# Two Mamba scans: the drives and reads of four groups dealt out anew between VectorE and GpSimd

**Profiler page.** One profiled execution on the slowest core, in us unless ns is written; L12 is line 12 of the kernel. 1 busy time (PEld: TensorE's weight loads), 2 busy tenths in 40 slices (PEclk: granted clock), 3 DMA queues, 4 the chain that ended last, 5 costly groups with the idle time before them and its releaser, 6 DMA issues.

```text
span 142.6 us, 1824 instructions; the slowest of 8 cores (139.3 to 142.6 us)
## 1 busy us (share of the span) xinstructions
PE 112.9 (79%) x559; PEld 64.0 (45%) x564; DVE 99.6 (70%) x270; ACT 85.1 (60%) x191; POOL 39.7 (28%) x69
## 2 busy tenths in 40 slices
PE   6999996997789878496995598099979979875730
PEld 2325772784343466122231196035544755644420
DVE  1403499988735247999669999959824299999661
ACT  3035989999079218999999941404620879890000
POOL 1485000599999610000056000000001000740010
PEclk9999999999999999655559555569999999999996
DMA  3998000000000000000000000000000000000000
GB/s 68 247 314 229 15 0 0 7 0 0 5 0 0 0 0 0 5 0 0 0 0 0 2 2 0 0 0 7 0 0 0 5 0 0 0 0 0 0 0 18
DMA packets 762, 3.29 MB, mean 23 GB/s; under 512 B 112, under 2 KB 176, under 8 KB 624
## 3 DMA queue, kind: packets, MB, share of 16 engines
q1 hardware_dynamic: 752, 3.18, 8.5%
HBM read 3.11 MB, written 0.07 MB: 22 GB/s over the span
## 4 chain that ended last, share of the span: by engine, by line
PE 32%; DVE 24%; ACT 20%; issue 13%; POOL 7%; DVEq 2%; POOLq 0%; ACTq 0%
PE psum L390 8%; POOL state_all L287 6%; DVE top L1045 6%; DVE read_all L1079 3%; ACT decay L772 3%; PE psum L556 3%; PE psum L613 3%; PE psum L577 3%; ACT above L837 3%; PE psum L551 2%; ACT attn L817 2%; ACT L747 2%; PE psum L625 2%; DVE state_all L973 2%; PE psum L409 2%
## 5 line engine op out<-in xcount | busy, mean ns | idle before, releaser
L390 PE MATMUL psum<-zeros 128*128 128x512 bf16 x74 | 23.9, 467 | 4.9 <-DVE top L1045 3.4
L468 PE MATMUL psum<-read_all,table_mid 128*128 128x256 f32 x64 | 16.7, 391 | 4.6 <-DVE read_all L978 4.6
L577 PE MATMUL psum<-above,push 128*128 128x256 bf16 x42 | 14.3, 373 | 7.1 <-ACT above L837 7.0
L837 ACT ACTIVATE above<-attn,neg_top 128x256 bf16<-128x256 f32 x42 | 18.6, 514 | 0.6 <-DVE neg_top L1019 0.6
L287 POOL TENSOR_TENSOR state_all<-dtu,b_copy 128x1024 f32<-128x1024 f32 x4 | 11.4, 2856 | 25.5 <-ACT b_copy L778 25.4
L1045 DVE MAX8 top<-psum 128x8 f32<-128x256 f32 x42 | 15.2, 419 | 2.3 <-PE psum L577 2.3
L973 DVE TENSOR_TENSOR_SCAN state_all<-decay,state_all 128x1024 f32<-128x1024 f32 (+1 forms) x8 | 15.1, 1882 | 1.0 <-POOL state_all L287 0.5
L281 POOL TENSOR_TENSOR gn_rs<-gn_var,neg_half 64x1 f32<-64x1 f32 x4 | 2.2, 552 | 46.7 <-DVE gn_var L940 46.7
L390 PEld LDWEIGHTS psum<-zeros 128*128 128x128 bf16 x78 | 7.8, 111 | 16.1 <-issue 8.0
L772 ACT ACTIVATE decay<-minus_dt,rate 128x255 f32<-128x255 f32 x32 | 14.1, 500 | 1.4 <-DVE minus_dt L967 1.3
L468 PEld LDWEIGHTS psum<-read_all,table_mid 128*128 128x128 f32 x64 | 11.0, 190 | 8.2 <-DVE read_all L978 7.2
(11 more groups left out here) (246 smaller groups left out, 226.6 us busy)
## 6 DMA issues: line engine op xcount, KB each, us to landing
table_late<-in_late SPq DMA_DIRECT2D x1, 1200.0 KB, 11.5
table_mid<-in_mid SPq DMA_DIRECT2D x1, 749.5 KB, 6.8
table_early<-in_early SPq DMA_DIRECT2D x1, 401.0 KB, 4.4
rows<-in_rows SPq DMA_DIRECT2D x1, 352.0 KB, 12.1
rows<-in_rows SPq DMA_DIRECT2D x1, 208.0 KB, 12.2
table_first<-in_first SPq DMA_DIRECT2D x1, 128.5 KB, 2.7
out<-out_sb SPq DMA_DIRECT2D x1, 64.0 KB, 2.0
```

The lines of the kernel that those rows point to most:

```text
L390: pe.matmul(bank(k, P, 512), zeros[:, 0:P], zeros[:], start=True, stop=True)
L468: ins = pe.matmul(bank(MAMBA_BANK["y"]), W["ident"], read[g][:, j, :], start=False, stop=(g == NCH - 1 and j == PER - 1))
L577: ins = pe.matmul(psum[:, SCORE_BANK[h], L * t:L * t + L], push[:], above[:, n % RING, :], start=False, stop=True, skip_group_check=True)
L837: act.activation(above[:, n % RING, :], attn[:, t, :], ACT.Relu, bias=neg_top[:, 1 + r, t:t + 1]).then_inc(AT["above"], 1)
```

**Old kernel.**

- device time, median of 3: 144.47 us (144.39 to 144.71)
- profiled execution: 144.39 us, span of its slowest core 142.6 us
- busy in the span: PE 112.9, DVE 99.6, ACT 85.1, POOL 39.7 us
- 18.88 to 37.50 us (first scan stage): DVE 16.69, ACT 16.49, PE 15.95, POOL 10.45 us busy of 18.62
- 115.77 to 134.50 us (second scan stage): DVE 17.54, PE 14.54, ACT 12.05, POOL 4.72 us busy of 18.73
- combining matmuls of the first stage, start of the first to end of the last: 27.86 to 29.68 us
- granted TensorE clock, share of full: 1.00 in both scan stages, 0.50 to 0.89 between 50 and 100 us

**Reference program.**

```python
def step(hst, ins):
    dt_t, B_t, C_t, u_t = ins
    dA = jnp.exp(dt_t[:, :, None] * A)
    hst = hst * dA + (dt_t * u_t)[:, :, None] * B_t[:, None, :]
    y_t = jnp.einsum('bdn,bn->bd', hst, C_t)
    return (hst, y_t)
...
y = ys.transpose(1, 0, 2) + u * D
y = y * jax.nn.silu(z)
return y @ W_out.T
```

**Modification.** VectorE now drives groups 0, 1 and 2, those of 1 and 2 in place in PSUM; GpSimd drives group 3 alone, from an SBUF copy of its B (two copy instructions of one bank each, as the banks 4 and 7 don't lie side by side). GpSimd also reads group 1, in two halves, from an SBUF copy of its C. TensorE spreads B in the order 0, 1, 3, 2 and C in the order 0, 1, 2, 3, into other banks, and its warming matmuls lie elsewhere. The weight products are made ahead of the first convolution, in place of five warming matmuls, and ScalarE copies them there.

```diff
@@ -35,7 +35,7 @@
 PADW = IMG + 2
 PER = 4
 NCH = NS // PER
-POOL_GROUPS = (2, 3)
+POOL_DRIVEN, POOL_READ = 3, 1
 HALVES = 2
 GN_EPS = LN_EPS = BN_EPS = 1e-5
 LOG_CLIP = math.log(1e-12)
@@ -89,8 +89,11 @@
         def bank(k, rows_=P, cols=L):
             return psum[0:rows_, k, 0:cols]
 
-        def two_banks(k):
-            return psum[:, k:k + 2, :].rearrange("p a (j t) -> p (a j) t", j=2)
+        def two_banks(pair):
+            return psum[:, pair[0]:pair[1] + 1, :].rearrange("p a (j t) -> p (a j) t", j=2)
+
+        def in_banks(pair, j):
+            return psum[:, pair[j // 2], L * (j % 2):L * (j % 2) + L]
 
         x1, x2, x3 = (sb(f"x{k}", [64, L]) for k in (1, 2, 3))
         out_sb = sb("out_sb", [64, L])
@@ -135,7 +138,7 @@
         decay = [sb(f"decay{k}", [P, PER, L]) for k in range(NCH)]
         state_all, read_all = sb("state_all", [P, NS, L]), sb("read_all", [P, NS, L])
         state, read = ([t[:, PER * k:PER * k + PER, :] for k in range(NCH)] for t in (state_all, read_all))
-        b_copy = {g: sb(f"b_copy{g}", [P, PER, L]) for g in POOL_GROUPS}
+        b_copy, c_copy = (sb(k, [P, PER, L]) for k in ("b_copy", "c_copy"))
 
 
         xpad = sb("xpad", [P, PADW, PADW])
@@ -156,7 +159,7 @@
         RING = 8
         above = sb("above", [P, RING, L], BF16)
         push = sb("push", [P, P], BF16)
-        keptT = [b_copy[g][:, QT * k:QT * k + QT, :] for g in POOL_GROUPS for k in range(2)][:TURNS]
+        keptT = [t[:, QT * k:QT * k + QT, :] for t in (c_copy, b_copy) for k in range(2)][:TURNS]
         top = sb("top", [P, TILES, 32])
         neg_top = sb("neg_top", [P, 4, TILES])
         Z, lnZ, mlz, floor, rZ, ent_row, Z2, rZ2 = (
@@ -198,9 +201,9 @@
         MB_COUNTS = {**{k: 1 for k in ("gates", "z", "sz", "conv", "u", "dt_ps", "abs", "exp", "ln", "base", "shifted", "comp",
                                        "dt", "dtu", "alog", "expA", "y2", "b_ps", "c_ps", "high", "second", "third",
                                        "high_ps", "second_ps", "c_high", "c_second", "c_third")}, "c_left_ps": 2,
-                     **{k: len(POOL_GROUPS) for k in ("b_copied", "pool_driven")}, "driven": NCH - len(POOL_GROUPS),
+                     "copied": 2, "pooled": 3, "driven": NCH - 1,
                      **{k: NCH for k in ("b_ready", "c_ready", "decays")}, "scanned": NCH + 1, "summed": 2 * NCH + 1,
-                     "read": NCH + 2}
+                     "read": NCH + 1}
         MB = sems("mb", MB_COUNTS)
 
         def nth(s, name, n):
@@ -220,8 +223,8 @@
 
         GN_BANK = [7, 7, 7, 0]
         MAMBA_BANK = {"conv": 2, "gates": 3, "dt": 7, "parts": (4, 5), "y": 6, "combined": 7}
-        B_BANK, C_BANK = {0: 0, 1: 0, 2: 4, 3: 4}, {0: 2, 1: 2, 2: 4, 3: 0}
-        C_ORDER = (0, 1, 3, 2)
+        B_BANK, C_BANK = {0: (0, 1), 1: (0, 1), 2: (2, 3), 3: (4, 7)}, {0: (2, 3), 1: (4, 5), 2: (0, 1), 3: (4, 5)}
+        B_ORDER = (0, 1, 3, 2)
         ORDER = [g * 4 + r for r in range(4) for g in range(2)]
         QK_BANK, V_BANK, ENT_BANK = 6, 7, 7
         ENT, ENT_ALL, GATE, TIES = (slice(at, at + n) for at, n in ((384, HEADS), (400, HEADS), (416, HEADS), (432, 1)))
@@ -280,12 +283,17 @@
                 pool.wait_ge(const["neg_half"], 1)
             pool.tensor_tensor(gn_rs[:], gn_var[:], neg_half[:], ALU.pow).then_inc(n["rs"], 1)
 
-        def drive_pool(pool, s, k):
-            m, g = MB, POOL_GROUPS[k]
+        def drive_read_pool(pool, s):
+            m = MB
             pool.wait_ge(m["dtu"], nth(s, "dtu", 1))
-            pool.wait_ge(m["b_copied"], nth(s, "b_copied", k + 1))
-            pool.tensor_tensor(state[g], dtu[:].unsqueeze(1).to_broadcast([P, PER, L]), b_copy[g][:],
-                               ALU.mult).then_inc(m["pool_driven"], 1)
+            pool.wait_ge(m["copied"], nth(s, "copied", 1))
+            pool.tensor_tensor(state[POOL_DRIVEN], dtu[:].unsqueeze(1).to_broadcast([P, PER, L]), b_copy[:],
+                               ALU.mult).then_inc(m["pooled"], 1)
+            pool.wait_ge(m["copied"], nth(s, "copied", 2))
+            pool.wait_ge(m["scanned"], nth(s, "scanned", POOL_READ + 1))
+            for states in (slice(0, 2), slice(2, 4)):
+                pool.tensor_tensor(read[POOL_READ][:, states, :], state[POOL_READ][:, states, :], c_copy[:, states, :],
+                                   ALU.mult).then_inc(m["pooled"], 1)
 
         def entropy_pool(pool, k):
 
@@ -328,8 +336,7 @@
                 if g == 0:
                     pool.wait_ge(xs_ready[0]["high"], 1)
             pool.tensor_scalar(diag_D[0][:], W["ident"], W["l0_D"], None, ALU.mult).then_inc(const["diag0"], 1)
-            for k in range(len(POOL_GROUPS)):
-                drive_pool(pool, 0, k)
+            drive_read_pool(pool, 0)
 
             pool.wait_ge(xs_ready[0]["low"], 1)
             pool.tensor_scalar(xsk[:], xs[0:64, KC - 1:], W["skip"], W["b_fc2"], ALU.mult, ALU.add).then_inc(const["xsk"], 1)
@@ -379,8 +386,7 @@
             for k in range(POOL_HEADS):
                 entropy_pool(pool, k)
             group_rsqrt_pool(pool, 2)
-            for k in range(len(POOL_GROUPS)):
-                drive_pool(pool, 2, k)
+            drive_read_pool(pool, 2)
             group_rsqrt_pool(pool, 3)
 
 
@@ -412,6 +418,7 @@
             pe.wait_ge(m["u"], nth(s, "u", 1))
             if s == 0:
                 pe.wait_ge(const["wdt0"], 1)
+                pe.wait_ge(combined_sb, 1)
             pe.matmul(bank(MAMBA_BANK["dt"]), wdt[s], u[:], start=True, stop=True).then_inc(m["dt_ps"], 1)
             parts_pe(pe, s, 0)
             direct_pe(pe, s, 0)
@@ -433,7 +440,7 @@
             for j in range(PER):
                 column = (direct[:, which, j, :] if s == 0
                           else W["l2_wBC"][:, NS * which + j:NS * which + j + 1].to_broadcast([P, P]))
-                ins = pe.matmul(two_banks((B_BANK, C_BANK)[which][0])[:, j, :], column, u[:], start=True, stop=True)
+                ins = pe.matmul(in_banks((B_BANK, C_BANK)[which][0], j), column, u[:], start=True, stop=True)
             ins.then_inc(MB[("b_ready", "c_ready")[which]], 1)
 
         def subtract_pe(pe, s, step):
@@ -458,12 +465,13 @@
 
         def spread_group(pe, s, which, g, at):
             for j in range(PER):
-                ins = spread(pe, s, which, PER * g + j, two_banks(at)[:, j, :])
+                ins = spread(pe, s, which, PER * g + j, in_banks(at, j))
             ins.then_inc(MB[("b_ready", "c_ready")[which]], 1)
 
         def sum_states(pe, s, g, states, reads):
 
-            pe.wait_ge(MB["read"], nth(s, "read", reads))
+            by = "pooled" if g == POOL_READ else "read"
+            pe.wait_ge(MB[by], nth(s, by, reads))
             for j in states:
                 ins = pe.matmul(bank(MAMBA_BANK["y"]), W["ident"], read[g][:, j, :], start=False, stop=(g == NCH - 1 and j == PER - 1))
             ins.then_inc(MB["summed"], 1)
@@ -486,35 +494,36 @@
             pe.wait_ge(m["third"], nth(s, "third", 1))
             pe.wait_ge(m["driven"], nth(s, "driven", 1))
             spread_group(pe, s, 0, 1, B_BANK[1])
+            spread_group(pe, s, 0, 3, B_BANK[3])
             if s == 0:
                 subtract_c_pe(pe, 1)
+            else:
+                keep_warm(pe, MAMBA_BANK["parts"][1], 8)
+            pe.wait_ge(m["read"], nth(s, "read", 1))
+            spread_group(pe, s, 0, 2, B_BANK[2])
+            sum_states(pe, s, 0, (0, 1), 1)
+            pe.wait_ge(m["copied"], nth(s, "copied", 1))
+            if s == 0:
                 pe.wait_ge(m["c_third"], 1)
-            spread_group(pe, s, 0, 2, B_BANK[2])
-            if s == 2:
-                keep_warm(pe, MAMBA_BANK["dt"], 8)
-            pe.wait_ge(m["read"], nth(s, "read", 1))
             spread_group(pe, s, 1, 1, C_BANK[1])
-            sum_states(pe, s, 0, (0, 1), 1)
-            pe.wait_ge(m["b_copied"], nth(s, "b_copied", 1))
-            spread_group(pe, s, 0, 3, B_BANK[3])
             sum_states(pe, s, 0, (2, 3), 1)
-            if s == 0:
-                combine_pe(pe)
             pe.wait_ge(m["scanned"], nth(s, "scanned", 2))
+            spread_group(pe, s, 1, 2, C_BANK[2])
+            pe.wait_ge(m["copied"], nth(s, "copied", 2))
             spread_group(pe, s, 1, 3, C_BANK[3])
+            keep_warm(pe, MAMBA_BANK["dt"], 4)
             sum_states(pe, s, 1, (0, 1), 2)
-            pe.wait_ge(m["b_copied"], nth(s, "b_copied", 2))
-            spread_group(pe, s, 1, 2, C_BANK[2])
-            sum_states(pe, s, 1, (2, 3), 2)
-            sum_states(pe, s, 2, (0, 1), 3)
-            sum_states(pe, s, 2, (2, 3), 3)
-            sum_states(pe, s, 3, (0, 1), 4)
-            sum_states(pe, s, 3, (2,), 5)
-            sum_states(pe, s, 3, (3,), 6)
+            sum_states(pe, s, 1, (2, 3), 3)
+            sum_states(pe, s, 2, (0, 1), 2)
+            sum_states(pe, s, 2, (2, 3), 2)
+            sum_states(pe, s, 3, (0, 1), 3)
+            sum_states(pe, s, 3, (2,), 4)
```

(47 more changed lines are left out.)

**Predicted.** VectorE was taken to set the pace in both scan stages, with only its waiting to go: 144.47 - 1.0 - 1.0, with a little more from decays computed earlier, gives 142.4 us, range 141.3 to 143.7.

**After the run.** The kernel now needs 1.5% less time.

The ratio of the changed kernel's time to the time of before is 0.9846, with a 95% interval of 0.9817 to 0.9874, so 1.5% faster (144.47 x 0.9846 = 142.2 us). The ratio rests on three of the 20 executions (141.48, 142.61 and 142.83 us), because the other 17 lie more than 1.5% above the fastest and count as slow. The spans of the three show no such core (their longest is 139.7 to 141.0 us, a late one takes 142.0 us or more), while 19 of 20 executions of the kernel before that were taken beside the experiments have one of 142.5 us or more.

The account below looks back on a forecast made before the run.

Parts of the forecast that it names:

- VectorE's own work stays the same, its waits go: First scan stage: one drive more, one read less, both 1.2 us; waits of 0.43 and 0.53 us go, about 1.0 us saved.
- a little more: Decays computed earlier: a small saving without a figure, beyond the two savings of 1.0 us.
- The third scan shortens by 1.0 us once its drive lies in PSUM: Second scan stage: third scan took 3.31 us against 2.29 us with its drive in PSUM; another 1.0 us saved.
- GpSimd's read falls beside the third drive and scan, not the last ones: GpSimd's read of group 1, estimated 2.4 us, starts after ScalarE's copy of C, about the second scan's end.
- Making the products ahead of the first convolution changes nothing: Ahead of the first convolution: five of seven warming matmuls (3.10 us for seven) make room for products of 1.8 us; no change.
- The strongest rival: GpSimd's late reads meet both stages' last scans, 1.0 us more each; TensorE's sums wait; near 145.3 us; slower given 0.08.

**Why the predicted time was right and not every step of it.**

The main cause of the measured outcome: dealing the drives and reads anew takes VectorE's waits out of both scan stages, and moving the weight products ahead of the first convolution gives part or nearly all of that back. With the new division, the products left in the scan stage and all warming matmuls kept, the kernel took 141.64 us, ratio 0.9791 (0.9748 to 0.9834). With the early products alone it took 148.48 us, ratio 1.0361. The two ratios do not multiply to the measured 0.9846 (their product is 1.014). On some cores TensorE's first matmuls on data run at the lower rate (1.11 us instead of 0.64 us for the first); these are called late cores. In the profiled executions, where such a core was always the slowest, the sum is 144.39 us before, 2.3 us less by the division (142.10 us), 2.1 us more by the early products (144.19 us). The 2.1 us are 3.35 us of later start (22.22 against 18.87 us), less 0.17 us in the first scan stage and less 1.08 us between the scan stages (76.65 against 77.73 us); the last is not explained.

**VectorE's own work stays the same, its waits go: right, and the first stage was sized too small.** The prediction counted 0.43 us (a wait for C) and 0.53 us (a wait for GpSimd's second drive) and left "a little more" for decays. The first scan stage went from 19.27 to 17.80 us with the division alone. So 1.5 us instead of 1.0 us came from the division. The term that was too small is that of the decays: VectorE's wait of 0.30 us for the second group's decays is gone as well, and the other 0.2 us are shorter gaps between its instructions. In the measured kernel the stage is 17.64 us, because its first drive waits for TensorE (1.16 us) and this hides one more wait for decays (0.21 us).

**The third scan shortens by 1.0 us once its drive lies in PSUM: right.** It took 3.31 us before and 2.29 us after, and the second scan stage went from 18.82 to 17.78 us on the slowest core. The Trainium skill ("SBUF — State Buffer", section "SBUF: two separate sides") states that a VectorE operation with two SBUF inputs and a GpSimd operation that reads SBUF share a port pair under an exclusive lock: the one that starts first has it for its whole length, and the other waits. The traces agree: the lengthened scans (3.31 us, and 2.32 instead of 1.22 us when GpSimd's other work ran into the last scan) had both inputs in SBUF, while scans with the drive in PSUM took 2.29 us beside a running GpSimd operation. Which engine pays depends on who starts first: in the second stage before, GpSimd's drive (124.16 us) was ahead of the third scan (125.35 us) and the scan was lengthened; in the first stage before, the third scan (28.92 us) was ahead of GpSimd's drive (29.01 us), the scan took 2.29 us and the drive 4.36 instead of 2.36 us.

**What the prediction did not see there.** The clock of 1.00 that had been read for this stage was that of one core. On five of the eight cores the second scan stage had taken 19.66 us before, because the granted clock fell while TensorE summed the states. The windows of core 2, before and then after:

```profile
128.00:132.00 4.00, 3.71 (x9) 2.96 (x10) 3.93 (x6) 0.00 (x0) 0.00 (x0) 0.57 0.00 0
```

```profile
128.00:132.00 4.00, 3.07 (x14) 2.20 (x13) 3.93 (x5) 1.38 (x2) 0.00 (x0) 1.00 0.00 0
```

The clock columns read 0.57 and 1.00. The change has four warming matmuls ahead of the last sums, and the stage takes 17.8 us on all cores. That these four hold the clock is likely, not shown. In the first scan stage, with the products behind the last spread in place of the four matmuls, the clock fell to 0.50 and the stage took 19.5 us on four cores and 21.1 us on one, but stayed 17.8 us on three; with the four matmuls kept and the products put earlier in the stage it took 17.8 us on all cores. In the second stage they were not taken away.

**GpSimd's read falls beside the third drive and scan, not the last ones: right in the second stage, late in the first.** The two halves took 2.50 us (an estimate of 2.4 us was given). In the second stage the read began at 125.07 us, right behind the second scan (to 124.93 us), as predicted. In the first it was to begin at about the end of the second scan, 30.48 us, but ScalarE's copy of C held it back until 32.66 us. It ran beside the third scan and read and ended at 35.16 us, 0.06 us after the last group's scan had begun (35.10 us). That scan kept its 1.22 us, by a narrow margin. The read was worth more than its length: with VectorE reading group 1 again the kernel took 145.49 us, ratio 1.0072, since GpSimd, free earlier, ran later work into the last scans of the first stage.

**Making the products ahead of the first convolution changes nothing: wrong.** This is the step that failed. The prediction added up TensorE's time, five warming matmuls less against 1.8 us of products more, and took the rate for granted. Its two figures belong to different rates: 3.10 us for seven warming matmuls was read on a core at the lower rate (1.69 us on a core at the full one), 1.8 us for the products at the full rate. At the lower rate the products occupied TensorE for 3.1 us (10.61 to 13.74 us), and the convolution began 1.1 us later than before (13.74 against 12.61 us). The larger part came behind it, 8.5 instead of 6.3 us from there to the first drive. The five matmuls had a use: without them TensorE reached its full rate later on the late cores and lost it on most of the early ones, for the matmuls between the first convolution and the first drive. On cores that began at the lower rate, four of these matmuls took 1.91 us instead of 1.03 us and the first drive started at 22.2 instead of 18.9 us. On cores that began at the full rate, the granted clock fell to 0.50 for some or all of the stretch from 12 to 18 us, and the first drive started up to 2.7 us later. With the products put back but only two warming matmuls, and nothing in the place of the other five, the first drive was still 2.0 to 2.3 us late on the late cores; the remaining 0.9 us are put down to the products' own time. The Trainium skill ("TensorE: Matmul & The Clock Gate", section "What's actually happening") says that activity releases the clock and that the number of slow matmuls at the start changes from run to run; here it differed between the cores of one execution, with the first matmul on data at 0.64 or 1.11 us. The same section puts the cost of the start below 1% of a typical kernel's span; with the new division and all warming matmuls kept, a late core made its first drive at 18.8 to 18.9 us and the others at 16.7 to 16.9 us, 2.0 us of a span of 140.3 us or 1.4%, and the measurement decides.

**The strongest rival did not come.** It had GpSimd's reads meet the last scans, 1.0 us more in each stage; the last scans took 1.22 us each as before, though the read of the first stage ended only as those scans began.

So the predicted 142.4 us lies on the measured 142.2 us partly by luck. Two errors cancel there: a gain in the scan stages that was counted too small (2.5 instead of 2.0 us and a little), and a loss at the start that was not counted. And the 142.2 us come from the three executions in which, by their spans, no late core set the time. Where one does, the loss is larger: 144.2 us, which is also the median of all 20 executions.

Open: what decides on a core whether TensorE's first matmuls run at the full or the lower rate, and why seven warming matmuls followed by the products brought the full rate by 14 us on one late core and only after 22 us on another, so that this order took 147.12 us. The stretch between the scan stages became 1.0 us shorter (77.63 to 76.65 us) on the slowest core; it varied from 76.3 to 79.1 us over the cores of kernels that don't differ in it, and was not looked into.

**What to carry to other kernels.**

A warming matmul ahead of a chain of dependent matmuls is part of that chain: before real work replaces it, compare the durations of the same later matmul on every core, not the sum of TensorE's time. When an engine sets the pace, give the other engine the piece that ends beside operations with an input in PSUM, and ask what that engine does next, since work that arrives earlier can run into the next scan. A change in two parts that act in different stages should be timed part by part; here the better half alone is worth 2.1% and both together 1.5% by the measured ratios, and 1.6% and 0.1% between the profiled executions, which all had a late core.

**What the runs showed of the hardware.**

- The granted clock of a window can read 1.00 while TensorE works at the lower rate: on the changed kernel's core 2 the windows from 16 to 18 and from 18 to 20 us show 1.00, and the four matmuls at 17.91 us took 1.91 us, exactly as the same four on core 6 at 13.66 us, where the clock of 14 to 16 us reads 0.50. The duration of a known matmul is the surer sign.
- The eight cores of one execution don't start alike. In the kernel before one core of eight had its first matmul on data at 1.11 us instead of 0.64 us, in the run with the early products alone four had.
- A shorter GpSimd queue made VectorE slower: half a scan took 2.32 instead of 1.22 us when one of GpSimd's later products had started just before it (31.11 against 31.27 us).
